# Attention denominators of heads 0 to 10 moved from TensorE transposes to VectorE block transposes and small transfers, with one addition of each sum done by a transfer

**Profile.** One profiled execution on the slowest core, in us unless ns is written; L12 is line 12 of the kernel. 1 busy time (PEld: TensorE's weight loads), 2 busy tenths in 40 slices (PEclk: granted clock), 3 DMA queues, 4 the chain that ended last, 5 costly groups with the idle time before them and its releaser, 6 DMA issues.

```text
span 297.4 us, 4566 instructions; the slowest of 8 cores (295.6 to 297.4 us)
## 1 busy us (share of the span) xinstructions
PE 277.3 (93%) x1649; PEld 241.0 (81%) x1649; DVE 268.0 (90%) x431; ACT 204.9 (69%) x298; POOL 33.9 (11%) x57
## 2 busy tenths in 40 slices
PE   6878998999999999999999999999999999999991
PEld 5767876887888788878887888788889998899890
DVE  4897798999998999899989998999699998989794
ACT  1476996778878887888787778776848653515560
POOL 3261200030002000200020002000200000402022
PEclk9999999999999999999999999999999999999998
DMA  5670111021102110211021101110000000000011
GB/s 156 153 157 32 61 46 37 0 71 37 35 0 73 35 36 2 71 35 37 1 70 35 39 1 35 37 35 1 1 2 0 2 2 1 0 2 0 2 36 35
DMA packets 16935, 10.53 MB, mean 35 GB/s; under 512 B 4624, under 2 KB 16400, under 8 KB 16912
## 3 DMA queue, kind: packets, MB, share of 16 engines
q1 hardware_dynamic: 16640, 10.24, 13.4%
q10 hardware_dynamic: 272, 0.00, 0.0%
HBM read 6.56 MB, written 0.52 MB: 24 GB/s over the span
## 4 chain that ended last, share of the span: by engine, by line
PE 51%; DVE 24%; ACT 9%; issue 9%; DMA 4%; POOL 2%; SPq 1%; POOLq 0%; DVEq 0%; ACTq 0%
PE ps_out L1084 16%; PE ps_s L1060 14%; PE ps_aux L1034 6%; PE ps_aux L1103 5%; DVE acc_y L699 4%; DVE p_lo L656 3%; PE ps_s L1177 3%; ACT p L473 3%; DVE sum_a L667 3%; ACT p_hi L474 3%; DMA wq_raw<-in_L_attn_Wq_dram 2%; PE ps_aux L1092 2%; DVE sum_b L842 2%; DVE den L686 2%; DMA qT<-q_turns 1%
## 5 line engine op out<-in xcount | busy, mean ns | idle before, releaser
L473 ACT ACTIVATE p<-ps_s 128x1024 f32<-128x1024 f32 x60 | 61.7, 1029 | 33.7 <-PE ps_s L1060 33.2
L656 DVE TENSOR_TENSOR p_lo<-p,p_hi 128x1024 fp32r<-128x1024 f32 x60 | 72.9, 1217 | 11.5 <-ACT p_hi L474 11.0
L474 ACT ACTIVATE p_hi<-ps_s 128x1024 fp32r<-128x1024 f32 x60 | 61.5, 1026 | 0.0
L1060 PE MATMUL ps_s<-qT_lo,kT_hi 128*128 128x512 f32 (+1 forms) x152 | 54.8, 360 | 0.8 <-DVE qT_lo L638 0.8
L1060 PE MATMUL ps_s<-qT_hi,kT_hi 128*128 128x512 f32 (+1 forms) x152 | 54.4, 358 | 0.0
L1060 PE MATMUL ps_s<-qT_hi,kT_lo 128*128 128x512 f32 (+1 forms) x152 | 54.4, 358 | 0.0
L1084 PE MATMUL ps_out<-p_hi,v_lo 128*128 128x512 f32 (+1 forms) x136 | 51.4, 378 | 0.0
L1084 PE MATMUL ps_out<-p_lo,v_hi 128*128 128x512 f32 (+1 forms) x136 | 50.2, 369 | 0.0
L1084 PE MATMUL ps_out<-p_hi,v_hi 128*128 128x512 f32 (+1 forms) x136 | 49.9, 367 | 0.0
L1060 PEld LDWEIGHTS ps_s<-qT_lo,kT_hi 128*128 128x128 f32 x152 | 28.7, 189 | 6.7 <-DVE qT_lo L638 2.1
L1060 PEld LDWEIGHTS ps_s<-qT_hi,kT_hi 128*128 128x128 f32 x152 | 28.6, 188 | 4.4
(11 more groups left out here) (168 smaller groups left out, 570.3 us busy)
## 6 DMA issues: line engine op xcount, KB each, us to landing
qT<-q_turns SPq DMA_DIRECT2D x48, 64.0 KB, 2.1
wq_raw<-in_L_attn_Wq_dram SPq DMA_DIRECT2D x8, 256.0 KB, 3.6
wo_raw<-in_L_attn_Wout_dram SPq DMA_DIRECT2D x8, 256.0 KB, 3.0
x_own<-in_L_attn_x_dram SPq DMA_DIRECT2D x2, 256.0 KB, 3.4
x_other<-in_L_attn_x_dram SPq DMA_DIRECT2D x2, 256.0 KB, 4.7
out_dram<-y SPq DMA_DIRECT2D x4, 128.0 KB, 1.8
wkv_raw<-in_L_attn_Wkv_dram SPq DMA_DIRECT2D x1, 256.0 KB, 6.6
wi_gate<-in_L_ffn_w_gate_dram SPq DMA_DIRECT2D x1, 256.0 KB, 6.4
```

The costliest lines, as they stand in the source:

```text
L473: act.activation(p32[n % NB][:, :], ps_s[n % 2][:, :], ACT.Exp, scale=SCALE)
L474: act.activation(p_hi[n % NB][:, :], ps_s[n % 2][:, :], ACT.Exp, scale=SCALE).then_inc(p_done, 1)
L656: nc.vector.tensor_tensor(p_lo[n % NB][:, :], p32[n % NB][:, :], p_hi[n % NB][:, :], ALU.subtract).then_inc(p_lo_done, 1)
L1060: ins = pe.matmul(ps_s[n % 2][:, j * (W // per):(j + 1) * (W // per)], kT[a][:, (j0 + j) * P:(j0 + j + 1) * P], qT[k % 2][w][:, hd, q], st ...
```

**Old kernel.**

| | before |
|---|---|
| median of 3 runs | 298.8 us |
| profiled execution | 299.22 us, span 297.4 us, cores 295.6 to 297.4 us |
| granted TensorE clock, all cores | 0.993 to 0.997 |
| TensorE busy | 277.3 us (93%) |
| VectorE busy | 268.0 us (90%) |
| ScalarE busy | 204.9 us (69%) |
| GpSimd busy | 33.9 us (11%) |
| VectorE additions into sum_a (L667), 26 | 31.4 us, 1209 ns each |
| VectorE p_lo (L656), 60 | 72.9 us, 1217 ns each |
| transfer of a 256 KB wq_raw, issue to landing | 3.6 us |
| chain that ended last | PE 51%, DVE 24%, ACT 9%, issue 9%, DMA 4% |

**Reference program.**

```python
xn = layernorm(x) * g_norm                       # x: 4 x 1024 x 256
q, k, v = xn @ Wq, (xn @ Wkv)[:, :128], (xn @ Wkv)[:, 128:]   # 16 heads of 128, one k and v
q, k = 4 * l2norm(16 * q), 4 * l2norm(k)
out = softmax(q @ k.T) @ v                       # per head; the denominator is the row sum of exp
x = layernorm(x + layernorm(out @ Wout) * g_out)
x = layernorm(x + ffn(x))                        # int8 weights, 256 -> 1024 -> 256, silu(gate) * up
```

**Change tried.** For heads 0 to 10, VectorE block-transposes p_sum (32 x 32 blocks) and reduces each block, SyncE moves the four partition quarters by four small transfers, and VectorE adds the four parts; TensorE's transposes of p_sum go. The wait of the output projection on the inverse goes for these heads, and the even head's wait on y_added moves from step 3 to step 6. For heads 0 to 11 the fourth unit is added into sum_a by an adding transfer issued by GpSimd, and the fold moves from step 1 or 5 to step 3 or 7. ScalarE's casts of the feed-forward weights move from steps 3 and 7 to 6 and 7. In two strided copies the order of the loops is swapped.

```diff
+    TURNED = 2 * PAIRS - 5
+        def adds(e):
+            return 2 * min(e, 2 * (PAIRS - 2))
...
+            def den_move(e):
+                sp.wait_ge(den_summed, e + 1)
+                if e >= 2:
+                    sp.wait_ge(den_sum, e - 1)
+                for i in range(QUADS):
+                    sp.dma_start(den_parts[:, e % 2, i, :], den_quads[i * B:(i + 1) * B, e % 2, :].rearrange("a (j t) -> a j t", j=QUADS)).then_inc(den_moved, 16)
...
             for k in range(PAIRS - 2):
+                if k >= 1:
+                    den_move(2 * k - 1)
                 for hd in range(2):
                     q_move(k + 1, hd)
+                den_move(2 * k)
...
+            def last_unit(e):
+                pool.wait_ge(a_done, adds(e) + 2)
+                pool.wait_ge(p_done, UH * (e + 1))
+                nc.gpsimd.dma_start(sum_a[:, :], p32[UH - 1][:, :], accum_op=ALU.add).then_inc(sum_added, 16)
+
             for k in range(PAIRS - 1):
                 q_rsqrt(k + 1)
+                if k < PAIRS - 2:
+                    last_unit(2 * k)
+                    last_unit(2 * k + 1)
...
-                    if e < WHOLE:
-                        act.wait_ge(a_done, 3 * e + max(j, 1))
+                    if e < 2 * (PAIRS - 2) and j == UH - 1:
+                        act.wait_ge(sum_added, 16 * (e + 1))
+                    elif e < WHOLE:
+                        act.wait_ge(a_done, adds(e) + max(j, 1))
...
-                    if k >= 1 and s in (3, 7) and 2 * (k - 1) + s // 6 < F_CASTS:
-                        cast(2 * (k - 1) + s // 6)
+                    if k >= 1 and s in (6, 7) and 2 * (k - 1) + s - 6 < F_CASTS:
+                        cast(2 * (k - 1) + s - 6)
...
             def sum_fold(e):
-                dve.wait_ge(a_done, 3 * e + 3)
-                if e >= 2:
-                    dve.wait_ge(den_mm, e - 1)
+                if e < 2 * (PAIRS - 2):
+                    dve.wait_ge(sum_added, 16 * (e + 1))
+                else:
+                    dve.wait_ge(a_done, adds(e) + 3)
+                if e >= TURNED + 2:
+                    dve.wait_ge(den_mm, e - 1 - TURNED)
+                elif e >= 2:
+                    dve.wait_ge(p_turned, e - 1)
...
+            def den_turn(e):
+                dve.wait_ge(p_summed, e + 1)
+                if e >= 1:
+                    dve.wait_ge(den_summed, e)
+                nc.vector.transpose(fold_b[:, :], p_sum[e % 2][:, :].rearrange("p (t a j) -> p t j a", a=B, j=QUADS)).then_inc(p_turned, 1)
+                dve.wait_ge(p_turned, e + 1)
+                nc.vector.tensor_reduce(den_quads[:, e % 2, :].rearrange("p (j t) -> p t j", j=QUADS),
+                                        fold_b[:, :].rearrange("p (t j b) -> p t j b", j=QUADS, b=B), AX.X, ALU.add).then_inc(den_summed, 1)
...
             def den_inverse(e):
-                dve.wait_ge(den_mm, e + 1)
                 ts = tiles(e)
-                nc.vector.tensor_reduce(den[:, e % 2, ts.start:ts.stop], den_ps(e), AX.X, ALU.add).then_inc(den_sum, 1)
+                if e < TURNED:
+                    dve.wait_ge(den_moved, 16 * QUADS * (e + 1))
+                    nc.vector.tensor_reduce(den[:, e % 2, :], den_parts[:, e % 2, :, :].rearrange("p i t -> p t i"), AX.X, ALU.add).then_inc(den_sum, 1)
+                else:
+                    dve.wait_ge(den_mm, e + 1 - TURNED)
+                    nc.vector.tensor_reduce(den[:, e % 2, ts.start:ts.stop], den_ps(e), AX.X, ALU.add).then_inc(den_sum, 1)
...
-                    if s == AT_DEN_EVEN:
+                    if s == AT_Y_EVEN:
                         den_inverse(2 * k)
-                    if s == AT_Y_EVEN:
                         y_add(2 * k)
...
-                    if s == 1:
-                        sum_unit(2 * k, 3)
+                    if s == UH - 1:
                         sum_fold(2 * k)
-                    if s == UH - 1:
+                        den_turn(2 * k)
                         sum_first_units(2 * k + 1)
                     if s == UH:
                         sum_unit(2 * k + 1, 2)
+                    if s == STEPS - 1:
+                        sum_fold(2 * k + 1)
+                        if 2 * k + 1 < TURNED:
+                            den_turn(2 * k + 1)
                     if s == UH + 1:
-                        sum_unit(2 * k + 1, 3)
-                        sum_fold(2 * k + 1)
...
-                if e < ITEMS - 1:
+                if TURNED <= e < ITEMS - 1:
                     pe.wait_ge(den_inv, e + 1)
...
-                    if s == AT_DEN_ODD and k >= 1:
+                    if s == AT_Y_ODD and k >= 1:
                         pe.wait_ge(q_copied, k + 2)
-                        denominators(2 * k - 1)
-                    if s == AT_Y_ODD and k >= 1:
                         project(2 * k - 1)
-                    if s == AT_DEN_EVEN:
+                    if s == AT_Y_EVEN:
+                        pe.wait_ge(q_copied, k + 2)
                         if k >= 1:
                             pe.wait_ge(y_added, 2 * k)
-                        else:
-                            pe.wait_ge(q_copied, k + 2)
-                        denominators(2 * k)
-                    if s == AT_Y_EVEN:
-                        pe.wait_ge(den_sum, 2 * k + 1)
                         project(2 * k)
```

More of the change, by code:

```diff
@@ L55, in bass_mqa_postln_swiglu_core @@
     HALVES = 2
-    AT_Q, AT_DEN_ODD, AT_Y_ODD, AT_DEN_EVEN, AT_Y_EVEN = 0, 1, 2, 3, 6
+    AT_Q, AT_DEN_ODD, AT_Y_ODD, AT_Y_EVEN = 0, 1, 2, 6
     AT_SCALE, AT_TURN, AT_MOVED, AT_QT = (1, 2), (1, 2), (4, 6), (4, 7)
@@ L111, in bass_mqa_postln_swiglu_core @@
         den = sb("den", [P, 2, HT], F32)
+        den_quads = sb("den_quads", [P, 2, QUADS * HT], F32)
+        den_parts = sb("den_parts", [P, 2, QUADS, HT], F32)
         rden = sb("rden", [P, 2, HT], F32)
@@ L163, in bass_mqa_postln_swiglu_core @@
         q_scaled, q_turned = map(sem, ("q_scaled", "q_turned"))
+        sum_added, p_turned, den_summed, den_moved = map(sem, ("sum_added", "p_turned", "den_summed", "den_moved"))
         qt_moved = [sem(f"qt_moved{hd}") for hd in range(2)]
@@ L439, in q_evac @@
                 if by_pe(k):
-                    act.activation(q32[:, :].rearrange("p (u a j) -> p u j a", a=B, j=QUADS),
-                                   ps[:, :].rearrange("p (u j a) -> p u j a", a=B, j=QUADS), ACT.Copy).then_inc(q_copied, 1)
+                    act.activation(q32[:, :].rearrange("p (u a j) -> p u a j", a=B, j=QUADS),
+                                   ps[:, :].rearrange("p (u j a) -> p u a j", a=B, j=QUADS), ACT.Copy).then_inc(q_copied, 1)
                 else:
@@ L606, in k_norm @@
                 dve.wait_ge(v_hi, i + 1)
-                k = ps[:, :].rearrange("p (t s j a) -> p t s j a", s=2, j=QUADS, a=B)[:, :, 0]
-                nc.vector.tensor_tensor(k32[:, half(i), :].rearrange("p t (a j) -> p t j a", j=QUADS), k,
-                                        k_rnorms[:, half(i)].unsqueeze(2).unsqueeze(3).broadcast_to((P, HT, QUADS, B)), ALU.mult).then_inc(k_normed, 1)
+                k = ps[:, :].rearrange("p (t s j a) -> p t s a j", s=2, j=QUADS, a=B)[:, :, 0]
+                nc.vector.tensor_tensor(k32[:, half(i), :].rearrange("p t (a j) -> p t a j", j=QUADS), k,
+                                        k_rnorms[:, half(i)].unsqueeze(2).unsqueeze(3).broadcast_to((P, HT, B, QUADS)), ALU.mult).then_inc(k_normed, 1)
             def v_split(i, ps):
@@ L664, in sum_unit @@
             def sum_unit(e, j):
-                dve.wait_ge(a_done, 3 * e + j - 1)
+                dve.wait_ge(a_done, adds(e) + j - 1)
                 nc.vector.tensor_tensor(sum_a[:, :], sum_a[:, :], p32[j][:, :], ALU.add).then_inc(a_done, 1)
             def sum_fold(e):
-                dve.wait_ge(a_done, 3 * e + 3)
-                if e >= 2:
-                    dve.wait_ge(den_mm, e - 1)
+                if e < 2 * (PAIRS - 2):
[6 more added lines that the diff above has]
+                    dve.wait_ge(p_turned, e - 1)
                 nc.vector.tensor_tensor(p_sum[e % 2][:, :], sum_a[:, 0:OWN], sum_a[:, OWN:W], ALU.add).then_inc(p_summed, 1)
```

**Predicted.** TensorE and VectorE were both taken to set the pace in the loop of six pairs. A pair would give back 0.7 us of 1.7, over six pairs 298.8 - 4.2 = 294.6 us, range 289.5 to 303 us.

**Effect.** New time over old: 1.0808, so slower.

The changed kernel takes 322.34 us (median of 4 runs, 321.11 to 323.6), the kernel before on the same chip 298.65 us: ratio 1.0808, 95% interval 1.0774 to 1.0841. The forecast was 294.6 us.

What follows compares the result with a forecast made beforehand.

Steps and rivals of the forecast that it cites:

- TensorE would be relieved of its transposes, 1.7 to 2.0 us a pair: Loop of six pairs: TensorE loses the transposes of three heads' denominators, 1.7 to 2.0 us, and could run at about 27.8 us a pair.
- A sum of busy times would set the pair: Loop of six pairs: TensorE about 27.8 us, VectorE some 27.5 us; a pair of 29.65 us gives back 0.7 us.
- one more chain of instructions that wait for each other: On VectorE in the loop, with hardly any idle time left: one more chain of waiting instructions, given no size.
- VectorE would save 0.6 us a pair: Each head loses a 1.21 us addition, gains a transpose of about 0.70 us and a sum of 0.2 us: 0.3 us less.
- The sum of four parts: New VectorE work in each head, adding the four parts of the denominators, estimated at 0.2 us.
- The adding transfer would take 5 to 8 us and just fit: Fourth unit into sum_a: 512 KB that also reads its target, 5 to 8 us, against about 6 to 9 us before the fold.
- The way to the slow side would be a late adding transfer: Transfer needs 9 us or more, VectorE waits 1 us or more at each of twelve folds: about 305 us; chance of slower 0.28.

**Why the prediction was wrong.**

The main cause of the 8% is the place of the added work in VectorE's queue. In step 3 the fold, block transpose and block sums (2.46 us) stand ahead of the low part of the turned q, for which TensorE's weight load had waited 0.17 us before, so there was no slack; in step 7 the same three stand ahead of the sums of squares that begin the way to the next q. With the transposes and block sums cut to one block of 32 columns, and every transfer, wait and fold left in, the kernel took 295.3 us, against 322.6 us for the changed kernel and 299.2 us for the kernel before on the same chip. That the place counts and not the amount is seen with the fourth unit added by VectorE again and the fold, transposes and block sums at the old place of the fold: 310.4 us on that chip, 12.2 us under the changed kernel, though VectorE then has 2.2 us more to do in a pair. (The adding transfers go with that edit, but they stand in the kernel of 295.3 us without a loss.)

- **TensorE would be relieved of its transposes, 1.7 to 2.0 us a pair.** They did go. But what a pair can gain was seen only with the block transposes and sums cut to one block: 29.65 to 29.03 us, 0.6 us, as TensorE then waits up to 0.9 us a pair for the low part of q.
- **A sum of busy times would set the pair.** This is the step that failed. The prediction added up what each engine has to do in a pair, 27.8 us on TensorE and 27.5 us on VectorE, and took some 29 us from that. VectorE's busy time indeed hardly changed (28.05 and 28.38 us a pair), but the pair grew from 29.65 to 34.15 us, because it is bound by a ring of waits. In the chain that ended last it runs: sums of squares, GpSimd's norm, ScalarE's scaling of q with two units of exps behind it in its queue, VectorE's p_lo, fold, block transpose and block sums, the low part of q behind them, the scores, the next exps, p_lo, the second fold, block transpose and block sums, and the next sums of squares. The prediction named "one more chain of instructions that wait for each other" and gave it no term of its own.
- **VectorE would save 0.6 us a pair.** Too much. The block transpose of p_sum takes 1.10 us, not the 0.70 us of the one for q that it was priced by; that is 0.8 us a pair, more than the whole saving, and VectorE's busy time rose by 0.3 us a pair. The sum of four parts, estimated at 0.2 us, took 0.17 us.
- **The adding transfer would take 5 to 8 us and just fit.** It landed in 4.8 us, just under that range, and nothing waited for it. Its price was indirect: to give it this time the fold had been moved to steps 3 and 7, and the new work stood there behind it. The Trainium skill ("DMA: Bandwidth & Descriptors", "Anatomy of one DMA — SWDGE (gpsimd) path") fits a transfer issued by GpSimd as 2.0 us plus its bytes at 436 GB/s, an estimate of 3.2 us for 512 KB; the measured 4.8 us is longer, and decides.
- **The way to the slow side would be a late adding transfer.** A slow side was foreseen, but not this mechanism: the transfer was in time. With the adding transfers left out, on a chip at a lower clock, TensorE still waited 1.75 to 3.3 us a pair for the low part of q; and with all of them in place, but the block transposes and sums cut to one block, the loss was gone.

Two things made the loss larger than the work added. After 3.44 us without a matmul TensorE ran at 0.50 of its clock for 5.48 us. On another core of the same execution the clock stayed at 1.00 behind the same wait, and the pair took 31.57 us in place of 34.15: the low clock costs 2.6 us of the 4.5. And with the sums of squares late, GpSimd's two instructions for the norm fell on VectorE's p_lo and addition and took 1.11 and 2.53 us in place of 0.20 and 1.64 us, 1.8 us more a pair on the same ring. GpSimd's 1.8 us and the 1.4 us that the cut to one block takes from each place overlap with waits that were there before; how they share the rest of the 5.1 us a pair between those two kernels was not measured.

The place alone does not make the change pay either. With the fourth unit added by VectorE and the fold back in steps 1 and 5 the kernel took 310.4 us, with VectorE busy for 29.0 of 30 us: there the work itself is close to VectorE's limit. With the transposes moved behind the low part of q, on a chip at a lower clock, it took 318.6 us where the kernel before took 313.9 us (312.5 against 301 us on the four cores with the better clock), as the inverse then waited up to 3.8 us for the small transfers. What the best order would give with the full clock stays open; so does what the adding transfers cost there, and what the moved casts and the swapped loop order of the copies do by themselves, though with all of these in place and only the block transposes and sums cut the kernel took 295.3 us.

**What to carry to other kernels.**

Before work is put into an in-order queue, ask which instruction stands behind it and how long its reader waits already: a wait of 0.17 us on a value is a warning that this value has no slack, although both engines look merely busy. Price the delay at that reader, with what follows from it (here a lower clock behind the wait, and a neighbour that is slowed), and not by the sum of busy times. Price an instruction by a row of its own access pattern: the same transpose of 128 x 512 values took 0.70 us in one layout and 1.10 us in the other.

**What the runs showed of the hardware.**

- A gap of 3.44 us on TensorE was followed by 5.48 us at a granted clock of 0.50 on the slowest core, in pair after pair, where the loop before ran at 1.00. On core 4 of the same execution the same gap was followed by 5.48 us at 1.00 in one pair and by 5.52 us at 0.69 in the next. With the block transposes and sums cut to one block, and waits for the low part of q of 0.9 us at most, the clock stayed at 1.00 from 60 to 210 us.
- GpSimd's addition of 128 x 8 values took 0.20 us when VectorE was idle and 1.11 us when it was released during a VectorE instruction with two SBUF inputs; it took 0.19 us beside a block transpose, in the kernel with the transposes moved behind the low part of q. An instruction of GpSimd that had begun before such a VectorE instruction was not slowed: 1.66 us from 122.16 us on, beside a p_lo from 122.74 us on, with the block transposes cut. The Trainium skill ("GPSIMD Engine Reference", "1. Specifications") has GpSimd's SBUF interfaces shared with VectorE, with contention where a VectorE instruction has two SBUF inputs; the traces agree.
- The issue of a 512 KB adding transfer kept GpSimd for 0.9 us, that of a one-column transfer for 0.6 us. The norm of q that came some 11 us after either was as fast as ever (0.19 and 1.66 us, 0.20 and 1.66 us).
- The block transpose read as `p (t a j) -> p t j a`, with a step of four values in the input, took 1.10 us; the transpose of q in its own layout took 0.70 us.
